# Node results in four slots, and earlier loads of masks and factors in the third convolution of a graph network kernel

**Profiler page.** The page is one execution under the profiler, slowest core; times in us unless marked ns, Lnnn a source line. Parts: engine busy times, 40 slices in busy tenths (PEclk is TensorE's granted clock), DMA queues, the critical chain, the costliest instruction groups (busy, mean ns, idle before and its releaser), DMA issues. The chain is left out here.

```text
span 6270.3 us, 115627 instructions
## 1 busy us (share of the span) xinstructions
PE 4618.0 (74%) x22351; PEld 2962.8 (47%) x22351; DVE 4234.9 (68%) x13899; ACT 3505.2 (56%) x8824; POOL 3406.1 (54%) x3543
## 2 busy tenths in 40 slices
PE   5777888888799997999997888788877774222222
PEld 2224555555444443666665666566655553222221
DVE  5667888888788887777776888788845553222222
ACT  6995666666699997565564555455544442111110
POOL 0004666666644443444443666566655555777777
PEclk9998999999999998999998888778878886555555
DMA  0002333333334343555554777566655553222222
GB/s 17 0 0 73 103 103 102 106 103 103 97 94 96 93 96 79 133 140 144 141 140 123 197 193 197 149 161 164 160 130 136 141 141 88 59 64 65 66 67 59
DMA packets 1144861, 677.32 MB, mean 108 GB/s; under 512 B 898421, under 2 KB 1096833, under 8 KB 1144744
## 3 DMA queue, kind: packets, MB, share of 16 engines
q1 hardware_dynamic: 1031784, 527.07, 31.0%
q0 software_dynamic: 112960, 148.99, 11.1%
HBM read 445.59 MB, written 232.61 MB: 108 GB/s over the span
## 5 line engine op out<-in xcount | busy, mean ns | idle before, releaser
L722 POOL DMA_INDIRECT xs<-t,idx x1176 | 1110.1, 944 | 942.9 <-DMA idx<-at 560.4
L722 POOL DMA_INDIRECT xs<-c,idx x784 | 762.8, 973 | 451.5 <-issue 227.3
L1195 PE MATMUL bank<-ident,msg 128*96 128x128 f32 (+1 forms) x1568 | 298.2, 323 | 825.7 <-ACT msg L990 736.7
L1493 DVE TENSOR_TENSOR_SCAN aggT<-goes,aggT,bank 96x512 f32<-96x512 f16 (+1 forms) x490 | 621.1, 1268 | 260.4 <-PE bank L1148 112.7
L1039 PE MATMUL bank<-cols,before 128*128 128x384 f32 x1756 | 746.6, 528 | 17.3 <-DVE wu_out L1332 14.1
L990 ACT ACTIVATE msg<-xs,now 128x96 f32<-128x96 f32 x784 | 225.6, 364 | 941.5 <-DMA xs<-c,idx 615.3
L1206 PE MATMUL bank<-w,aggT 96*128 96x96 f32 (+1 forms) x3136 | 565.4, 340 | 233.8 <-DVE aggT L1493 233.7
L1195 PEld LDWEIGHTS bank<-ident,msg 128*96 128x96 f32 (+1 forms) x1568 | 215.4, 159 | 980.1 <-ACT msg L990 613.6
L1206 PEld LDWEIGHTS bank<-w,aggT 96*128 96x128 f32 (+1 forms) x3136 | 521.7, 251 | 277.2 <-issue 194.4
L722 POOL DMA_INDIRECT xd<-in_x_dram,idx x392 | 373.3, 952 | 397.8 <-DVE xn L1563 230.2
L1668 DVE SCALAR_TENSOR_TENSOR y<-bank,now,rows 128x96 f32<-128x96 f32 x392 | 97.3, 311 | 717.7 <-PE bank L1206 717.7
(11 more groups left out here) (232 smaller groups left out, 11047.1 us busy)
## 6 DMA issues: line engine op xcount, KB each, us to landing
t<-xn SPq DMA_DIRECT2D x294, 192.0 KB, 2.2
xd<-t SPq DMA_DIRECT2D x294, 192.0 KB, 3.6
goes<-goes_d SPq DMA_DIRECT2D x392, 128.0 KB, 3.3
xd<-in_x_dram SPq DMA_DIRECT2D x196, 192.0 KB, 2.4
t<-xo SPq DMA_DIRECT2D x196, 192.0 KB
hd<-t SPq DMA_DIRECT2D x196, 192.0 KB
hs<-t SPq DMA_DIRECT2D x196, 192.0 KB
out_dram<-oo SPq DMA_DIRECT2D x196, 192.0 KB
```

Source lines behind the costliest of these rows:

```text
L722: nc.gpsimd.indirect_dma_start(out=into, out_offset=None, in_=table, in_offset=bass.IndirectOffsetOnAxis(ap=indices, axis=0)).then_inc(don ...
L1195: ins = nc.tensor.transpose(bank[g.at(2)][0:m, c * P:(c + 1) * P], msg[:, g.at(2), c, 0:m], ident[:])
L1493: nc.vector.tensor_tensor_scan(aggT[0:m, s, :], goes[0:m, s, 0:GE], source(g), aggT[0:m, before, GE - 1:GE], ALU.mult, ALU.add)\
```

**Old kernel.**

| | before |
|---|---|
| time, median of 3 runs | 6277.82 us (6273.39 to 6284.81) |
| profiled execution, own time | 6272.14 us |
| its span | 6270.3 us |
| TensorE (PE) busy | 4618.0 us (74%) |
| VectorE (DVE) busy | 4234.9 us (68%) |
| ScalarE (ACT) busy | 3505.2 us (56%) |
| GpSimd (POOL) busy | 3406.1 us (54%) |
| granted TensorE clock, mean | 0.852 |

**Task.**

```python
h = jnp.maximum(_layernorm(x), 0.0)
x = x + L0(h, edge_index, edge_attr_32, ...)   # gated messages, update MLP, layernorm
h = jnp.maximum(_layernorm(x), 0.0)
x = x + L1(h, ..., edge_attr_96, src, dst)     # edge MLP times drop mask, segment sum, update MLP
h = jnp.maximum(_layernorm(x), 0.0)
x = x + L2(h, edge_index, W, b)                # (sum of h[src] @ W + b) / degree
h = jnp.maximum(_layernorm(x), 0.0)
x = x + L3(h, src, dst, W0, b0, W1, b1, W2, b2)

# L3, three convolutions:
for W, b in zip(weights, biases):
    m = segment_sum((h * norm_src)[src], dst) * norm_dst
    h = relu(m @ W + b)
```

**Modification.** The results of node groups go to four slots instead of two, the fourth being the first slot of `xo`, and their store has the lag 9 instead of 7 node groups. In the third convolution (`k=2`) SyncE's loads of the mask and of the destination factors have lags smaller by two edge groups, and so has the store of the convolution's rows. The scratch of `degree_roots` moves out of that slot of `xo`, and the tail of the third convolution is two steps longer.

```diff
-    last = EG + most if k < 2 else max(EG + most, EG + 10)
+    last = EG + most if k < 2 else max(EG + most, EG + 12)
...
+        node_out = [oo[:, 0, :, :], oo[:, 1, :, :], oo[:, 2, :, :], xo[:, 0, :, :]]
...
-                   dict(x_in=(4, 1, 1), x_again=(4, 1, 1), o_out=(2, 1, 1)))
+                   dict(x_in=(4, 1, 1), x_again=(4, 1, 1), o_out=(4, 1, 1)))
...
-                sp.dma_start(node_view(out, node_start(g.j)), oo[:, g.at(2), :, :]).then_inc(nd["o_out"][g.at(2)].sem, 16)
+                sp.dma_start(node_view(out, node_start(g.j)), node_out[g.at(4)]).then_inc(nd["o_out"][g.at(4)].sem, 16)
...
-                stages += [(conv_load, 4)] + ([(nd_load, 5)] if k > 0 else [])
+                ahead = 2 if k == 2 else 0
+                stages += [(conv_load, 4 - ahead)] + ([(nd_load, 5 - ahead)] if k > 0 else [])
                 stages += [(out_load, 6)] if k == 3 else []
-                stages += [(conv_store, 9)] if k < 3 else []
+                stages += [(conv_store, 9 - ahead)] if k < 3 else []
                 if k < 3:
-                    woven(sp, k, stages, [(node_load, 0), (node_res_load, 3), (node_store, 7)])
+                    woven(sp, k, stages, [(node_load, 0), (node_res_load, 3), (node_store, 9)])
...
             def node_finish(g):
                 need(dve, nd["x_again"][g.at(4)], landed(g, 4))
-                need(dve, nd["o_out"][g.at(2)], freed(g, 2))
+                need(dve, nd["o_out"][g.at(4)], freed(g, 4))
                 dve.sem_inc(dve_turn, 1)
                 need(dve, nd["u1"], g.j + 1)
-                nc.vector.tensor_tensor(oo[:, g.at(2), :, :], node_res[:, g.at(4), :, :], tok(bank[6]), ALU.add)\
+                nc.vector.tensor_tensor(node_out[g.at(4)], node_res[:, g.at(4), :, :], tok(bank[6]), ALU.add)\
...
-                    degree_roots(norms_of[:, 1, :], deg[:], [b[:, :, :, :].rearrange("p s c d -> p (s c d)")[:, i * ET:(i + 1) * ET]
-                                                              for b in (xo, drop) for i in range(2)], nd_made)
+                    degree_roots(norms_of[:, 1, :], deg[:], [b.rearrange("p s c d -> p (s c d)")[:, 0:ET] for b in
+                                                              (xo[:, 1:3, :, :], y[:, 0:2, :, :], drop[:, 0:2, :, :],
+                                                               yg[:, 0:2, :, :])], nd_made)
```

More of the change, by code:

```diff
@@ L530, in node_store @@
                     before = g.shift(-1)
-                    need(sp, nd["o_out"][before.at(2)], landed(before, 2))
+                    need(sp, nd["o_out"][before.at(4)], landed(before, 4))
                 sp.sem_inc(sp_turn, 1)
-                sp.dma_start(node_view(out, node_start(g.j)), oo[:, g.at(2), :, :]).then_inc(nd["o_out"][g.at(2)].sem, 16)
+                sp.dma_start(node_view(out, node_start(g.j)), node_out[g.at(4)]).then_inc(nd["o_out"][g.at(4)].sem, 16)
             def x_src_store(g):
@@ L698, in _ @@
                 need(sp, conv[3]["scattered"][s], ended(EG, 6, s, G))
-            for s in range(2):
-                need(sp, nd["o_out"][s], ended(NG, 2, s))
+            for s in range(4):
+                need(sp, nd["o_out"][s], ended(NG, 4, s))
             sp.wait_ge(rows_ready, 32)
@@ L781, in _ @@
                     need(pool, before_ph[out_of][s], ended(EG, many, s))
-                for s in range(3):
-                    if k == 0:
+                for s in range(4):
+                    if k == 0 and s < 3:
                         need(pool, e1["h_out"][s], ended(EG, 3, s))
-                    if k == 3 and s < 2:
-                        need(pool, nd["o_out"][s], ended(NG, 2, s))
+                    if k == 3:
+                        need(pool, nd["o_out"][s], ended(NG, 4, s))
                 if k == 0:
```

**Outcome.** The edit saved 2.5% of the run time.

| | before | after |
|---|---|---|
| time, median | 6277.82 us (6273.39 to 6284.81) | 6117.27 us (6113.87 to 6123.18) |
| span of the profiled execution | 6270.3 us | 6115.7 us |
| third convolution, start to start of the next | 4570.06 to 5238.52, 668.5 us | 4573.87 to 5080.40, 506.5 us |

The ratio of after to before is 0.9749, with a 95% interval of 0.9736 to 0.9762. The third convolution became 162 us shorter, the span 154.6 us: the whole gain lies there, and the other stages together are some 7 us longer. The convolutions' starts are those of the small memset on VectorE that opens each of them.

The account below looks back on a forecast made before the run. It took the third convolution to be bound by a loop of VectorE, SyncE and DMA over late masks, holding TensorE. Saving 3.2 us in each of 33 triples, about 106 us, gave 6172 us, range 6130 to 6225.

Parts of the forecast that it names:

- the loop over late landings: Third convolution: late masks and factors make VectorE, SyncE and DMA a loop TensorE hangs on; 136.4 us of TensorE waiting.
- the node part is neutral: Node groups: four slots with store lag 9 keep the distance between store and reuse, so hardly any change.
- The feared delay of the last convolution by later node stores: Final convolution waits for later last node stores, about 12 us more; within the slower case, 6290 us, chance 0.04.
- the length of a triple without the loop: Third convolution: 19.85 us a triple of edge groups less 3.2 us of TensorE's 4.1 us scan wait, leaving 16.6 us.
- TensorE's 15.7 us of busy time a triple: Third convolution: TensorE is busy 15.7 us of each 19.85 us triple.
- The second convolution's 17.1 us a triple: Comparison stage with more VectorE work and without the late mask, said to need 17.1 us a triple.
- GpSimd's wait for indices: Third convolution: GpSimd's wait, 6.3 us each time, said to leave room for the gain.
- which wait stands ahead of the loads: Third convolution, SyncE's order: the mask is issued only after a residual load waiting for VectorE's newest node addition; 3.86 us idling.

**Why the direction was right and the size too small.**

**The main cause.** In the kernel before, SyncE issued the third convolution's masks and destination factors behind waits for the newest node work, and their landings closed a loop that took 19.85 us for three edge groups (a triple). One turn of it in the chain of waits, from a node addition on VectorE through the residual load released by it, the mask load behind that, the scan and TensorE to another node addition, took 19.66 us. With both loads two groups sooner the loop is open, and the stage runs at the pace at which GpSimd issues gathers: 12 x 1.25 us = 15.0 us a triple, measured 14.96 us. The stage lost 162 us (668.5 to 506.5 us) and the kernel went from 6277.82 to 6117.27 us.

**Right: the loop over late landings, and where it lies.** The prediction had VectorE waiting for masks and factors that SyncE issued too late. With the earlier lags alone, on the kernel before, the time was 6109.66 us, the whole gain; both waits are gone from the profile after. With one group of lead instead of two the time was the same, 6118.54 us: what counted was to leave the newest node work's wait, not a long lead.

**Right: the node part is neutral.** The forecast was that node results in four slots, stored two groups later, keep the distance between store and reuse. The slots and the later node store alone measured a ratio of 0.9997 (0.9987 to 1.0006). The feared delay of the last convolution by later node stores did not show there either.

**The step that failed: the length of a triple without the loop.** The sum took back 3.2 of TensorE's 4.1 us of waiting for the scan in each of 33 triples, 106 us, which left 16.6 us a triple. Measured were 14.96 us, 4.89 us saved, 161 us, and 6117.27 us lies below the range of 6130 to 6225. Even TensorE's whole wait, 33 x 4.1 = 135 us, would have been too little. The floor was taken from the wrong engine, in two ways:

- TensorE's 15.7 us of busy time a triple was treated as work that remains. It fell to 13.43 us with the same matmuls: the mean of one went from 212 to 181 ns while the granted clock went from 0.81 to 0.89. The clock does not account for all of it: an estimate from these numbers, 212 x 0.81 / 0.89, is 193 ns, and where the rest comes from is not shown. Of the 4.89 us, 2.24 are shorter TensorE busy time and 2.65 shorter TensorE idle time. Neither is the cause of the pace: with the filler matmuls (whose result nothing reads) left out the time was 6113.94 us and with more of them 6114.03 us.
- The second convolution's 17.1 us a triple was a poor yardstick. It has more VectorE work (448.75 us busy in 550, against 292.33 in 420), and leaving out the filler there as well did not shorten the kernel (6120.31 us). What paces it is not shown.

GpSimd's wait for indices was quoted only as room for the gain, at 6.3 us each time; that mean takes in one wait of 43.0 us at the stage's start, and between 4700 and 5150 us it is 107.4 / 21 = 5.1 us. Per triple it was nearly the size of the gain: 107.4 us in 22.67 triples is 4.74 us each, and 33 x 4.74 is 156 us. A fifth gather for each group shows from both sides that GpSimd's issue sets the pace after the change and did not before: 117 us more on the changed kernel, where GpSimd's pace makes 98 x 1.25 = 122 us, and no measurable difference on the kernel before. The Trainium skill, page "DMA: Bandwidth & Descriptors", section "SWDGE vs HWDGE vs iDMA", says that software on GpSimd computes the descriptors of the transfers that GpSimd issues. The trace agrees so far as that each gather holds GpSimd for 0.94 us, with 0.30 us to the next; what it does in that time no run here shows.

**Half right: which wait stands ahead of the loads.** The prediction named the residual load, which waits for the node addition. That wait is there, but the load of node rows, which waits for ScalarE's normalization, holds SyncE too. These are SyncE's waits in the kernel before, between 4700 and 5150 us (total, times, longest; L523 is the residual load, L518 the load of node rows):

```profile
SPq L523 <- DVE oo L1455: 121.8, 44, 6.2
SPq L518 <- ACT hd L852: 73.4, 41, 4.5
```

With only the mask early, the factors followed the load of node rows and were waited for 6.7 us, one such wait for nearly every triple. The Trainium skill, page "DMA: Bandwidth & Descriptors", section "Anatomy of one DMA — SWDGE (gpsimd) path", says that DMA engines do not wait on semaphores and that any such wait happens on the issuing sequencer, before dispatch. The section is about DMAs that GpSimd issues; for SyncE's loads the chain of waits agrees, with the factor load issued 2.7 us after that load of node rows and behind it in order.

**Not foreseen: the two loads do not add up.** The mask alone measured a ratio of 0.9984, the factors alone 0.9953, both together with the store's lag kept 0.9753. Each late load closes a loop by itself, and hardly shorter: with only the mask early a triple still takes 19.9 us (271 gathers in 450 us), with only the factors early 19.3 us (280). With only the mask early one turn was read in the chain of waits: late factors, VectorE's product, the scan, TensorE, ScalarE's normalization of nodes, the load of node rows that waits for it, and behind it the next factors, 18.7 us. Why the two loops come out so nearly equal is not shown.

**What to carry to other kernels.**

For the gain of opening a loop, ask each engine for its length of a round without waits, busy time and issue gaps together, and take the longest; the idle time of the engine that comes out longest is the first estimate of the gain, to be tested by giving that engine more work before and after. Here it was GpSimd, with 15.1 us. TensorE's 15.7 us looked longer, but its busy time is no safe floor: it shrank to 13.4 us as its gaps closed. Where one queue issues in order, several late loads can each hold the same loop: move them all ahead of the wait, and don't judge the move by one alone.

**What the runs showed of the hardware.**

TensorE's granted clock in the third convolution was 0.81 before the change; after it, 0.73 without filler, 0.89 with five filler matmuls a triple and 0.97 with eight, and the last three ran the stage at the same pace, 337 gathers in 420 us. TensorE's mean time of a matmul fell from 212 to 181 ns when only the waits around it changed. GpSimd's gather issues in this convolution took 943 ns on average before and 944 ns after, with 0.30 us to the next where nothing else was waited for; 15 in place of 12 for a triple made it 18.7 us in place of 14.96.
